# Splitting every 125-row transfer in two, loading x in pieces, and a new order of the first stage in a two-layer graph network

**Profile.** One profiled execution on the slowest core, in us unless ns is written; L12 is line 12 of the kernel. 1 busy time (PEld: TensorE's weight loads), 2 busy tenths in 40 slices (PEclk: granted clock), 3 DMA queues, 4 the chain that ended last, 5 costly groups with the idle time before them and its releaser, 6 DMA issues. The chain is left out here.

```text
span 1674.0 us, 25033 instructions
## 1 busy us (share of the span) xinstructions
PE 1396.8 (83%) x7439; PEld 1163.8 (70%) x7439; DVE 1109.2 (66%) x1926; ACT 849.9 (51%) x753; POOL 556.8 (33%) x597
## 2 busy tenths in 40 slices
PE   0467777769989969289999999999999999995893
PEld 0456666657767757167888888888888888884772
DVE  2376665664444466368888888888888888862355
ACT  0110000013333322278888888888888888873451
POOL 0076666650000010444334433444334433301520
PEclk9989999989999979599999999999999999995997
DMA  5256665632222233432323323232233323203001
GB/s 133 73 141 174 171 172 164 172 96 76 75 67 75 70 122 124 136 101 85 90 80 88 95 81 86 83 95 85 84 86 85 94 84 88 57 1 102 0 0 61
DMA packets 69811, 156.97 MB, mean 94 GB/s; under 512 B 11874, under 2 KB 17634, under 8 KB 69770
## 3 DMA queue, kind: packets, MB, share of 16 engines
q0 software_dynamic: 26880, 88.10, 18.5%
q1 hardware_dynamic: 42178, 67.34, 13.7%
q10 hardware_dynamic: 712, 1.03, 0.2%
HBM read 143.56 MB, written 12.87 MB: 93 GB/s over the span
## 5 line engine op out<-in xcount | busy, mean ns | idle before, releaser
L1236 POOL DMA_INDIRECT X<-xa_rows,idx_a x168 | 209.6, 1248 | 443.9 <-DVE U L1109 402.2
L1016 ACT ACTIVATE U<-U 128x2048 f32<-128x2048 f32 x168 | 321.5, 1914 | 29.0 <-DVE U L1105 28.5
L387 PE MATMUL l_ps<-S,rows 128*128 128x128 f32 x1344 | 198.1, 296 | 89.8 <-DMA rows<-h_rows,l_idx 42.6
L944 PE MATMUL pz<-w_hi,h_hi 128*128 128x512 f32 x672 | 272.4, 405 | 0.0
L944 PE MATMUL pz<-w_hi,h_lo 128*128 128x512 f32 x672 | 263.6, 392 | 0.0
L944 PE MATMUL pz<-w_lo,h_hi 128*128 128x512 f32 x672 | 262.5, 391 | 0.0
L555 ACT ACTIVATE g_hi<-G 128x625 fp32r x64 | 46.5, 727 | 412.2 <-PEq L562 262.8
L387 PEld LDWEIGHTS l_ps<-S,rows 128*128 128x128 f32 x1344 | 174.4, 203 | 113.5 <-issue 92.4
L1109 DVE TENSOR_TENSOR U<-U,X 128x2048 f32<-128x2048 f32 x84 | 191.8, 2284 | 9.0 <-ACT U L1016 8.8
L372 POOL DMA_INDIRECT rows<-h_rows,l_idx x168 | 161.3, 960 | 87.2 <-issue 42.4
L951 PEld LDWEIGHTS pg<-one,U 128*128 128x128 f32 x1344 | 172.9, 198 | 18.7 <-DVE U L1109 7.2
(11 more groups left out here) (152 smaller groups left out, 2295.4 us busy)
## 6 DMA issues: line engine op xcount, KB each, us to landing
coef<-in_bases SPq DMA_DIRECT2D x64, 256.0 KB, 2.6
ea<-in_edge_attr SPq DMA_DIRECT2D x84, 128.0 KB
wx<-xb_parts SPq DMA_DIRECT2D x168, 64.0 KB
xb_parts<-parts_b SPq DMA_DIRECT2D x10, 500.0 KB
etype_b<-in_etype SPq DMA_DIRECT2D x8, 336.0 KB, 9.2
rows<-h_rows,l_idx POOLq DMA_INDIRECT x168
dst_b<-in_dst_e SPq DMA_DIRECT2D x42, 64.0 KB
X<-xa_rows,idx_a POOLq DMA_INDIRECT x168
```

The source lines that it names most:

```text
L387: mm = eng.matmul(ps[:, bank, c * NB * WN:(c + 1) * NB * WN], rows[:, q, c * P:(c + 1) * P], S[:, q, :, :].rearrange("p b n -> p (b n)"), ...
L944: mm = eng.matmul(pz2[:, k % 2, :], part[:, k % 2, c * P:(c + 1) * P], w[:, c, :], start=(n == 0), stop=(n == 3 * KC - 1))
L1016: return eng.activation(u[:, d % 2, :], (u if source is None else source)[:, d % 2, :], func, bias=bias)
L1236: eng.indirect_dma_start(X[:, s, k * D:(k + 1) * D], None, xa_rows, bass.IndirectOffsetOnAxis(ap=idx_a[:, s, k:k + 1], axis=0))\
```

**Timings so far.**

| | us |
|---|---|
| time, median of 3 runs (lowest, highest) | 1671.75 (1667.55, 1677.49) |
| profiled execution: span from first to last instruction | 1674.0 |
| first stage: x issued; scatter stage's first work | 1.20; 77.30 |
| first stage: edge types issued; their second half in use | 16.52 to 36.11; 42.70 |
| first stage: coefficients finished on VectorE | 60.19 |
| normalising the ten tiles, from the first statistics | 30.56 to 37.26, then 44.48 to 52.48 |
| node products: w1 (two loads of 1 MB) issued; last store issued | 595.54; 673.40 |
| node MLP: first issues; last VectorE operation ends | 1525.75; 1666.17 |
| TensorE busy, whole span | 1396.8 (83%) |
| mean granted TensorE clock (1.0 is 2.4 GHz) | 0.949 |

**Task.**

```python
# _layernorm: (x - mean) / sqrt(var + 1e-5)
h = jnp.maximum(_layernorm(x, axis=-1), 0.0)
# layer 0: relational graph convolution (32 relations, 8 bases)
weight = jnp.einsum('rb,bio->rio', w_comp, bases)
h_rel = jnp.einsum('ni,rio->rno', h, weight)
msg = h_rel[etype, src] * norm
x = x + jax.ops.segment_sum(msg, dst, num_segments=n_nodes) + h_bias
# layer 1: edge MLP, then node MLP; mish(v) = v * tanh(softplus(v))
h = jnp.maximum(_layernorm(x, axis=-1), 0.0)
edge_feat = jnp.concatenate([h[src], h[dst], edge_attr], axis=-1)
m = mish(mish(edge_feat @ W1 + b1) @ W2 + b2)
agg = jax.ops.segment_sum(m, dst, num_segments=n_nodes)
out = mish(jnp.concatenate([h, agg], axis=-1) @ W3 + b3) @ W4 + b4
y = h + out
x = x + (y - mean(y)) * rsqrt(var(y) + 1e-5) * gamma + beta
```

**Patch.** Every transfer between memory and an array of 125 partitions is split in one of 112 partitions and one of 13, with the semaphore counts doubled. x is loaded in five pieces of two tiles (so ten transfers), each with its own semaphore. Source indices, norm and the edge types are issued by ScalarE instead of SyncE. VectorE makes the index checks first, then the statistics and the normalised h0, and only then the one-hot edge types; the clamp of h0 at zero moves from VectorE to ScalarE as a Relu. In parts left out of this diff the same split and doubled counts are made in the node products' wait counts and the waits on the broadcast rows.

```diff
@@ -33,6 +33,7 @@
 NB = 8
 NP = 125
 NT = N // NP
+NP_CUTS = (slice(0, 112), slice(112, NP))
 TG = 4
 GROUPS = -(-E // (P * TG * 2)) * 2
 T = GROUPS * TG
@@ -131,7 +132,7 @@
             coef_ps = psum(st, "coef_ps", [P, CHUNKS, 2, 512])
 
             idx_in = sem(st, "idx_in")
-            x_in = sem(st, "x_in")
+            x_in = [sem(st, f"x_in{i}") for i in range(NT // 2)]
             type_in = [sem(st, f"type_in{i}") for i in range(CHUNKS)]
             made = sem(st, "made")
             pads = sem(st, "pads")
@@ -154,19 +155,15 @@
                 def _(eng):
 
                     eng.dma_start(dst_idx[:, :], dst_t).then_inc(idx_in, 16)
-                    eng.dma_start(x1[:, :, :], x_v).then_inc(x_in, 16)
-                    eng.dma_start(src_idx[:, :], src_t).then_inc(idx_in, 16)
-                    eng.dma_start(norm_sb[:, :], norm_t).then_inc(idx_in, 16)
-                    types = etype.rearrange("(c j q e) -> c q j e", c=CHUNKS, q=QT, e=P)
-                    for c in range(CHUNKS):
-                        for q in range(QT):
-                            rows = etype_b[q * R:(q + 1) * R, c, :].rearrange("p (j e) -> p j e", e=P)
-                            eng.dma_start(rows, types[c, q].partition_broadcast(R))\
-                                .then_inc(type_in[c], 16)
+                    for i in range(NT // 2):
+                        for own in NP_CUTS:
+                            eng.dma_start(x1[own, 2 * i:2 * i + 2, :], x_v[own, 2 * i:2 * i + 2, :])\
+                                .then_inc(x_in[i], 16)
                     for t in range(0, NT, 2):
                         eng.wait_ge(h_at, t + 2)
-                        eng.dma_start(h0_v[:, t:t + 2, :], h0[:, t:t + 2, :]).then_inc(h_out, 16)
-                    eng.wait_ge(h_out, 16 * (NT // 2))
+                        for own in NP_CUTS:
+                            eng.dma_start(h0_v[own, t:t + 2, :], h0[own, t:t + 2, :]).then_inc(h_out, 16)
+                    eng.wait_ge(h_out, 32 * (NT // 2))
 
                 @block.gpsimd
                 def _(eng):
@@ -204,13 +201,6 @@
                         .then_inc(base_done, 1)
                     eng.wait_ge(base_done, 5)
                     eng.tensor_copy(half_f[:, :], half_i[:, :]).then_inc(base_done, 1)
-
-                    eng.wait_ge(x_in, 16)
-                    for t in range(NT):
-                        eng.bn_stats(stats[:, t, :], x1[:, t, :]).then_inc(stat, 1)
-                    for t in range(NT):
-                        eng.wait_ge(stat, t + 1)
-                        eng.bn_aggr(mv[:, t, :], stats[:, t, :]).then_inc(stat, 1)
 
                     eng.wait_ge(base_at, 1)
                     eng.tensor_tensor(dst_rel[:, 0:T], dst_idx[:, :], base_ps[:, 0:T], ALU.subtract)\
@@ -238,21 +228,23 @@
                     eng.tensor_scalar(wide[:, :], wide_f[:, 0:1], (WN / 2) ** 2, None, ALU.is_ge)\
                         .then_inc(flag_at, 1)
 
-                    for c in range(CHUNKS):
-                        eng.wait_ge(type_in[c], 16 * QT)
-                        eng.tensor_scalar(type_hot[:, c, :], etype_b[:, c, :], rel_id[:, :], None,
-                                          ALU.is_equal).then_inc(hot, 1)
-
+                    for t in range(NT):
+                        eng.wait_ge(x_in[t // 2], 32)
+                        eng.bn_stats(stats[:, t, :], x1[:, t, :]).then_inc(stat, 1)
+                    for t in range(NT):
+                        eng.wait_ge(stat, t + 1)
+                        eng.bn_aggr(mv[:, t, :], stats[:, t, :]).then_inc(stat, 1)
                     eng.wait_ge(std_at, 1)
                     eng.reciprocal(rstd[:, :], std[:, :]).then_inc(norm_at, 1)
                     eng.wait_ge(norm_at, 1)
                     for t in range(NT):
                         eng.tensor_scalar(h0[:, t, :], x1[:, t, :], mv[:, t, 0:1], rstd[:, t:t + 1],
                                           ALU.subtract, ALU.mult).then_inc(norm_at, 1)
-                    for t in range(NT):
-                        eng.wait_ge(norm_at, 2 + t)
-                        eng.tensor_scalar(h0[:, t, :], h0[:, t, :], 0.0, None, ALU.max)\
-                            .then_inc(h_at, 1)
+
+                    for c in range(CHUNKS):
+                        eng.wait_ge(type_in[c], 16 * QT)
+                        eng.tensor_scalar(type_hot[:, c, :], etype_b[:, c, :], rel_id[:, :], None,
+                                          ALU.is_equal).then_inc(hot, 1)
 
                     for c in range(CHUNKS):
                         for h in range(2):
@@ -292,12 +284,23 @@
 
                 @block.scalar
                 def _(eng):
+                    eng.dma_start(src_idx[:, :], src_t).then_inc(idx_in, 16)
+                    eng.dma_start(norm_sb[:, :], norm_t).then_inc(idx_in, 16)
                     eng.wait_ge(consts, 6)
                     for q in range(QT):
                         eng.dma_start(wc[q * R:(q + 1) * R, q, :], w_comp).then_inc(wc_in, 16)
+                    types = etype.rearrange("(c j q e) -> c q j e", c=CHUNKS, q=QT, e=P)
+                    for c in range(CHUNKS):
+                        for q in range(QT):
+                            rows = etype_b[q * R:(q + 1) * R, c, :].rearrange("p (j e) -> p j e", e=P)
+                            eng.dma_start(rows, types[c, q].partition_broadcast(R))\
+                                .then_inc(type_in[c], 16)
                     eng.wait_ge(stat, 2 * NT)
                     eng.activation(std[:, :], mv[:, :, 1:2].squeeze(2), ACT.Sqrt, bias=eps[:, :])\
                         .then_inc(std_at, 1)
+                    for t in range(NT):
+                        eng.wait_ge(norm_at, 2 + t)
+                        eng.activation(h0[:, t, :], h0[:, t, :], ACT.Relu).then_inc(h_at, 1)
 
 
         with ExitStack() as st:
@@ -537,12 +540,14 @@
                     eng.wait_ge(lo_at, 2 * (r * pieces + m) + 2)
                     eng.dma_start(wb[:, m % 2, :], bases[b, c * P:(c + 1) * P, :])\
                         .then_inc(wb_in[m % 2], 16)
-            eng.dma_start(bias[:, :], h_bias.partition_broadcast(NP)).then_inc(bias_in, 16)
+            for own in NP_CUTS:
+                eng.dma_start(bias[own, :], h_bias.partition_broadcast(own.stop - own.start))\
+                    .then_inc(bias_in, 16)
             rounds(eng, body)
 
         @block.gpsimd
         def _(eng):
-            eng.wait_ge(bias_in, 16)
+            eng.wait_ge(bias_in, 32)
             for t in range(NT):
                 eng.tensor_tensor(x1[:, t, :], x1[:, t, :], bias[:, :], ALU.add).then_inc(biased, 1)
 
@@ -654,7 +659,9 @@
                 eng.dma_start(w1ab[:, a * KC:(a + 1) * KC, :],
                               w1[a * D:(a + 1) * D, :].rearrange("(c p) n -> p c n", p=P))\
                     .then_inc(w1_in[a], 16)
-            eng.dma_start(b1b[:, :], b1.partition_broadcast(NP)).then_inc(b1_in, 16)
+            for own in NP_CUTS:
+                eng.dma_start(b1b[own, :], b1.partition_broadcast(own.stop - own.start))\
+                    .then_inc(b1_in, 16)
 
             eng.dma_start(raw2[:, :, :], w2.rearrange("(c p) n -> p c n", p=P)).then_inc(edge_in, 16)
             eng.dma_start(b2b[:, :], b2.partition_broadcast(P)).then_inc(edge_in, 16)
@@ -665,13 +672,15 @@
             eng.dma_start(xb_parts[N:NPAD, :, :], pad_b[:, :, :].bitcast(F32)).then_inc(pad_out, 16)
             for t in range(NT):
                 eng.wait_ge(ab_at, 2 * t + 1)
-                eng.dma_start(xa_v[:, t, :], rows_a[:, t % 2, :]).then_inc(ab_out[t % 2], 16)
+                for own in NP_CUTS:
+                    eng.dma_start(xa_v[own, t, :], rows_a[own, t % 2, :]).then_inc(ab_out[t % 2], 16)
                 eng.wait_ge(parts_at, 2 * t + 2)
-                eng.dma_start(xb_v[:, t, :, :], parts_b[:, t % 2, :, :].bitcast(F32))\
-                    .then_inc(ab_out[t % 2], 16)
+                for own in NP_CUTS:
+                    eng.dma_start(xb_v[own, t, :, :], parts_b[own, t % 2, :, :].bitcast(F32))\
+                        .then_inc(ab_out[t % 2], 16)
             eng.wait_ge(pad_out, 16)
             for s in range(2):
-                eng.wait_ge(ab_out[s], 32 * (NT // 2))
+                eng.wait_ge(ab_out[s], 64 * (NT // 2))
 
         @block.vector
         def _(eng):
...
@@ -1424,8 +1433,9 @@
             eng.dma_start(raw[:, 0:KC, :], w4.rearrange("(c p) n -> p c n", p=P)).then_inc(w4_in, 16)
             for t in range(NT):
                 eng.wait_ge(f3, t + 1)
-                eng.dma_start(out_v[:, t, :], x1[:, t, :]).then_inc(stored, 16)
-            eng.wait_ge(stored, 16 * NT)
+                for own in NP_CUTS:
+                    eng.dma_start(out_v[own, t, :], x1[own, t, :]).then_inc(stored, 16)
+            eng.wait_ge(stored, 32 * NT)
 
         @block.tensor
         def _(eng):
@@ -1474,7 +1484,9 @@
         @block.scalar
         def _(eng):
```

(12 more changed lines are left out.)

**Estimate beforehand.** TensorE-bound edge stages stay; the change acts at seams waiting for transfers. Savings of 29, 5, 7 and 3 us sum to 44, less perhaps 1 for doubled issues, giving 1628 us, 8 times in 10 between 1613 and 1644.

**Outcome.** Run time went down by 3.0%.

The changed kernel takes 1623.78 us (median of 4 runs, 1622.29 to 1626.59); the kernel before took 1674.62 us beside it (4 runs, 1667.55 to 1678.09). The ratio is 0.970, 95% interval 0.966 to 0.974: 44 to 56 us faster. The profiled span went from 1674.0 to 1620.4 us.

A forecast was written before the change was run, and what follows sets the result against it.

The forecast's parts named there:

- x, 2.5 MB in 28 us, and w1, 2 MB in 9.3 us: Transfer rates: a 125-row transfer seems to use about a third of the engines; 112 rows should use nearly all.
- First stage: Start of the kernel: next stage starts near 48 us instead of 77.30, 29 us saved.
- The order of events: First stage: ScalarE issues types until about 20, square root, VectorE normalises, one-hots; products start near 28 and end the stage.
- x and the edge types landed after 21 us: First stage: x and types together, 28 us and 13 us before, should take about 21 us.
- the tail of 8.9 us: Node products: from the last store's issue to the next stage, 8.9 us become about 4, 5 us saved.
- 7 us from beta's rows: Node MLP start: beta's rows land 19 us after issue; TensorE's second tile would wait on w3 instead, 7 us saved.
- 3 for the output store and the bias ahead of the products with the bases: Later seams: the bias ahead of the bases and the final output store save 3 us together.
- The 1 us put down for the doubled issues: Whole kernel: doubled issues cost perhaps 1 us back, as most lie beside other work.
- The sum of 44 less 1 us: Whole kernel: savings of 29, 5, 7 and 3 us sum to 44; doubled issues cost perhaps 1 us back.
- The forecast's way to a slower kernel: First stage: split pieces keep the old rate and share it with types; 8 us added, about 1680 us; slower: chance 0.01.

**Why the prediction was right, and what it left unsaid.**

The main cause is the row count of a transfer. While x was almost alone on the 16 DMA engines, 4 to 10 us into the execution, its 125-row transfer filled 0.33 of their time, that of 5.3 engines, at 120 GB/s. Split in 112 and 13 rows, in the old order and on the one queue, it filled 1.06 of it (packets on one engine overlap, so that the share can pass 1) at 272 GB/s. That kernel, with the transfers split and nothing else changed, took 1624.9 us against 1623.8 with everything and 1672.5 before. With everything but the split the kernel took 1667.0. With as many pieces cut at 63 and 62 rows it took 1724.9 (one run).

The Trainium skill, page "DMA: Bandwidth & Descriptors", section "Why a DMA increments its semaphore by 16 and not by 1", says that a transfer uses the largest number of engines, at most 16, that divides the size of the slowest dimension of both its sides. By that rule 125 rows use 5 engines, 112 use 16, 13 use 13, 63 use 9 and 62 use 2. The traces agree: 5.3 engines' time for 125 rows, all 16 after the split in 112 and 13, and a share of 0.13, 2 engines of 16, near the end of the h0 stores that were cut at 63 and 62.

Point by point:

- The forecast said that x, 2.5 MB in 28 us, and w1, 2 MB in 9.3 us, differ because of 125 against 128 rows. Right, shown by the whole transfer, the cut at 112 and 13 and the cut at 63 and 62. It was inferred from two transfers of the same trace that differ in shape; that is how such a limit is found in a profile.
- First stage: the forecast had the next stage near 48 us, 29 saved. Measured 49.24, 28 saved, and with only x and the h0 stores split the timed gain was 28 us (ratio 0.983). The order of events was right: ScalarE held by its issues until 21.9 (forecast 20), products from 30.1 (forecast 28), and the stage ending on them instead of on the h0 stores. Part of the 2 us is a table load of 1.28 us on ScalarE ahead of the square root, which the forecast left out.
- The forecast had x and the edge types landed after 21 us. That was too early: the last of the eight type transfers was issued at 19.8 and none landed less than 8.9 us after its issue, so the types were complete near 29 us. It cost nothing, since VectorE came to them only at 28.34, but in the old order with the split VectorE waited 2.5 us for their second half, until 31.39.
- The forecast did not part the split from the new order and the second queue. On top of the split these two are worth 0.04 us of stage (49.28 against 49.24) and 1.1 us between medians, within the spread. The indices come 12 us sooner (4.84 against 16.90) and the normalised h0 9.4 us sooner, but VectorE makes the one-hots last, so the 18.1 us of coefficient products, which now bound the stage, start 1.1 us later. Without the split the order and the queue saved 7 us of the stage and 0.3% of the time.
- Node products: the forecast had the tail of 8.9 us become about 4, 5 saved. The tail went to 3.6, but the stage lost only 3.5 us in the changed kernel. TensorE's products there started at half the granted clock (1.2 of 2.4 GHz, 0.43 us from one to the next against 0.23) and kept it from 571.4 to 577.5, 6.1 us, where before it was 3.1 us (608.8 to 611.9). With every transfer behind the first stage split and the first stage left alone, the stage lost 4.9 us.
- Node MLP: the forecast had 7 us from beta's rows, and 3 for the output store and the bias ahead of the products with the bases. The start gave 6.1 us (first product of the second tile 17.9 instead of 24.0 us into the stage). The tail behind the last VectorE operation gave 5.1 us (7.8 to 2.7) and was the term that was too small. The bias gave nothing in the changed kernel: the first bases arrive 0.9 us sooner, and the stage takes 242.8 us as before. The 1 us put down for the doubled issues was not isolated by any run.
- The sum of 44 less 1 us stands against 44.1 us between the second profile of the kernel before (span 1664.5) and that of the changed kernel (1620.4), and against 50.8 us between medians (interval 44 to 56). That it meets the 44.1 so closely is partly luck: the node products came out 1.5 us too high in it and the node MLP 2 us too low. The forecast of 1628 us was 4 us high. Two halves timed by themselves, 28 us for the first stage and 21 us for the rest (17 to 25), account for 49 of the gain. Where the few microseconds beyond the 44.1 come from was not settled. The two profiled runs were the fastest of their kernels, and stages that the change does not touch differ between profiles: the edge MLP took 841.4 to 845.7 us, and the scatter stage once 10 us more.
- The first profile of before and the one after invite a wrong reading: 9.6 us appear to be saved in the scatter stage, whose code is the same. A second profile of the unchanged kernel has that stage at 265.6 us, as all others do. The first one ran at a mean granted clock of 0.94 in that stage against 0.97. Whether typical runs of the kernel before meet the longer form more often than those of the changed one is open.
- The forecast's way to a slower kernel, pieces that move at the old rate, did not come about for 112 and 13 rows. For 63 and 62 rows it did, and worse: 52 us slower than before.

**What to carry to other kernels.**

Look at the busy share of the DMA engines while one large transfer is alone on them. Here it was a third, with the kernel waiting, and another shape of the same transfer moved its bytes 2.3 times as fast. The cut that helped was at 112, the largest multiple of 16 in 125, with the remainder sent separately; it costs one more issue. The only other cut that was tried, at 63, was worse than none, so a cut has to be measured. When a stage's transfers shrink, ask what ends it next before adding a new order: here it was 18 us of small matmuls, which the reordering left 1 us later than the split alone did.

**What the runs showed of the hardware that was not expected.**

- Two pieces of 63 and 62 rows are slower than one of 125: the kernel's node products went from about 6 us to 8.97 us a tile, and the scatter stage began at 93.6 us, where with whole transfers in the same new order it began at 70.3.
- The engines' share rose 3.2 times with the split (0.33 to 1.06), but the bytes per us only 2.3 times (120 to 272 GB/s).
- Types on a second queue do not run beside a 125-row x for free: with nothing split, the last of five pieces of x was in use at 38.7 us, where x ahead of the types on one queue was in use at 30.6. ScalarE was held by issuing eight transfers for 31.1 us there and for 18.3 us with the split, and could not compute meanwhile.
- The same instructions of the scatter stage took 265.4 to 266.7 us in seven profiles of seven kernels and 275.5 us in an eighth, at a granted clock of 0.94 instead of 0.97.
